# Inverse deviations as GpSimd powers, silu of z inside the rounds, normalising by ScalarE: the last two stages of a selective-scan and attention kernel

## What was changed

- Both stages: the inverse deviation of a chunk's tokens is `(var + 1e-5) ** -0.5`, an addition and a power by GpSimd on 128 x 4 elements, where ScalarE took a square root and VectorE a reciprocal.
- VectorE then computes `shift = -mean * inverse deviation` (one small instruction), and ScalarE normalises with `Identity(x * scale + bias)`. VectorE did this before with four `tensor_scalar` instructions a chunk.
- `phase3`: silu of z and the product for z move into the rounds, one chunk ahead; ScalarE loads one table (silu) and no square-root table.
- `phase3`: the steps of the rounds lie closer together, so there are two rounds fewer (`LAST` 7 to 5). `phase4` keeps its number of rounds.

```diff
-    LAST = 7
+    LAST = 5
...
         @block.gpsimd
+            def y_deviation(e):
+                pool.wait_ge(ymv_done, e + 1)
+                need(pool, yn_done, e - 1)
+                nc.gpsimd.tensor_scalar(yvar[:, :], ymv[:, e % 2, :, 1], EPS, None, ALU.add).then_inc(yvar_done, 1)
+                pool.wait_ge(yvar_done, e + 1)
+                nc.gpsimd.tensor_tensor(yr[:, e % 2, :], yvar[:, :], power[:, :], ALU.pow).then_inc(yr_done, 1)
...
-            for i in range(NCH + 3):
+            for i in range(NCH + 4):
+                if chunk(i):
+                    y_deviation(i)
                 if chunk(i + 1):
                     add_orders(i + 1)
                 if chunk(i - 3):
-                    e = i - 3
+                    deviation(i - 3)
+                if chunk(i - 1):
+                    e = i - 1
                     pool.wait_ge(silu_done, CT * (e + 1))
                     pool.wait_ge(aff_done, CT * (e + 1))
                     nc.gpsimd.tensor_tensor(gate[:, :, cols(e)], gate[:, :, cols(e)], aff[:, e % 2, :, :], ALU.mult
...
         @block.vector
+            def y_scale(e):
+                dve.wait_ge(yr_done, e + 1)
+                need(dve, yn_done, e - 1)
+                nc.vector.scalar_tensor_tensor(yshift[:, e % 2, :], ymv[:, e % 2, :, 0], -1.0, yr[:, e % 2, :], ALU.mult, ALU.mult
+                                               ).then_inc(yshift_done, 1)
...
             for i in range(NCH + LAST):
                 if chunk(i):
                     y_statistics(i)
-                if chunk(i - 1):
-                    y_normalise(i - 1)
-                if chunk(i):
                     y_aggregate(i)
-                if chunk(i - 4):
-                    residual(i - 4)
-                if chunk(i - 6):
-                    centre(i - 6)
-                if chunk(i - 5):
-                    statistics(i - 5)
-                    aggregate(i - 5)
+                    y_scale(i)
+                if chunk(i - 2):
+                    residual(i - 2)
+                if chunk(i - 3):
+                    statistics(i - 3)
+                    aggregate(i - 3)
+                    scale(i - 3)
...
         @block.scalar
-            for e in range(NCH):
+            def gate_silu(e):
                 for t in range(CT):
                     act.wait_ge(z_mm, CT * e + t + 1)
                     nc.scalar.activation(gate[:, t, cols(e)], pz[:, t, :], ACT.Silu, bias=keep["z_bias"][:, t:t + 1]
                                          ).then_inc(silu_done, 1)
-            nc.scalar.preload_act_table(ACT.Sqrt)
...
+            def normalise(e):
+                act.wait_ge(yshift_done, e + 1)
+                need(act, norm_mm, e - 1)
+                for j in range(4):
+                    last = nc.scalar.activation(yn[:, e % 2, j, :], y_rows[:, 4 * e + j, :], ACT.Identity,
+                                                bias=yshift[:, e % 2, j:j + 1], scale=yr[:, e % 2, j:j + 1])
+                last.then_inc(yn_done, 1)
...
+            gate_silu(0)
             for i in range(NCH + LAST):
...
                 if chunk(i):
+                    normalise(i)
+                if chunk(i + 1):
+                    gate_silu(i + 1)
+                if chunk(i - 1):
+                    affine(i - 1)
+                if chunk(i - 4):
+                    centre(i - 4)
...
         @block.tensor
+            project_z(0)
             for i in range(NCH + LAST):
+                if chunk(i + 1):
+                    project_z(i + 1)
+                if chunk(i):
+                    to_channels(i)
+                if chunk(i - 2):
+                    project_out(i - 2)
+                if chunk(i - 3):
+                    to_tokens(i - 3)
                 if chunk(i - 5):
+                    add_gram(i - 5)
```

In `phase4` the loops change so (`deviation`, `scale` and `normalise` are as in `phase3`):

```diff
         @block.gpsimd
-            for g in range(NCH):
+            for i in range(NCH + LAST):
+                if chunk(i):
+                    deviation(i)
+                if chunk(i - 5):
+                    finish(i - 5)
...
         @block.vector
             for i in range(NCH + LAST):
                 if chunk(i):
                     residual(i)
-                if chunk(i - 1):
-                    invert(i - 1)
-                    normalise(i - 1)
-                if chunk(i):
                     statistics(i)
                 if chunk(i - 3):
                     rectify(i - 3)
                 if chunk(i):
                     aggregate(i)
+                    scale(i)
                 if chunk(i - 3):
                     quantise_hidden(i - 3)
...
         @block.scalar
                 if chunk(i + 1):
                     split_att(i + 1)
                 if chunk(i):
-                    deviation(i)
+                    normalise(i)
```

More of the change, by code:

```diff
@@ L858, in phase3 @@
 def phase3(nc, a, late, ytok, keep, x1, rstd, att):
-    LAST = 7
+    LAST = 5
     TJ = L // 128
+    EPS = 1e-5
     ctx = ExitStack()
@@ L874, in phase3 @@
         ymv = sb("p3_ymv", [128, 2, 4, 2])
-        ysd = sb("p3_ysd", [128, 4])
         yr = sb("p3_yr", [128, 2, 4])
-        eps = sb("p3_eps", [128, 1])
+        yshift = sb("p3_yshift", [128, 2, 4])
+        yvar = sb("p3_yvar", [128, 4])
+        var = sb("p3_var", [128, 4])
+        power = sb("p3_power", [128, 4])
         bst = sb("p3_bst", [128, 4, 6])
         mv = sb("p3_mv", [128, 2, 4, 2])
-        tsd = sb("p3_tsd", [128, 4])
+        shift = sb("p3_shift", [128, 2, 4])
         gram = sb("p3_gram", [C + 1, C + 1])
@@ L900, in phase3 @@
         ymv_done = sem("p3_ymv_done")
-        ysd_done = sem("p3_ysd_done")
         yr_done = sem("p3_yr_done")
+        yshift_done = sem("p3_yshift_done")
+        yvar_done = sem("p3_yvar_done")
+        var_done = sem("p3_var_done")
+        power_set = sem("p3_power_set")
         yn_done = sem("p3_yn_done")
@@ L911, in phase3 @@
         mv_done = sem("p3_mv_done")
-        tsd_done = sem("p3_tsd_done")
         rstd_done = sem("p3_rstd_done")
+        shift_done = sem("p3_shift_done")
         xh_done = sem("p3_xh_done")
@@ L973, in add_orders, with deviation @@
                 nc.gpsimd.tensor_tensor(y_rows[:, part, :], y_rows[:, part, :], y_cols[:, part, :], ALU.add).then_inc(y_done, 1)
+            def y_deviation(e):
[4 more added lines that the diff above has]
+                nc.gpsimd.tensor_tensor(yr[:, e % 2, :], yvar[:, :], power[:, :], ALU.pow).then_inc(yr_done, 1)
+            def deviation(e):
+                pool.wait_ge(mv_done, e + 1)
+                nc.gpsimd.tensor_scalar(var[:, :], mv[:, e % 2, :, 1], EPS, None, ALU.add).then_inc(var_done, 1)
+                pool.wait_ge(var_done, e + 1)
+                nc.gpsimd.tensor_tensor(rstd[:, e, :], var[:, :], power[:, :], ALU.pow).then_inc(rstd_done, 1)
+            nc.gpsimd.memset(power[:, :], -0.5).then_inc(power_set, 1)
             add_orders(0)
-            for i in range(NCH + 3):
+            pool.wait_ge(power_set, 1)
+            for i in range(NCH + 4):
+                if chunk(i):
+                    y_deviation(i)
                 if chunk(i + 1):
@@ L1004, in y_aggregate @@
                 dve.wait_ge(yst_done, e + 1)
-                need(dve, yn_done, e - 1)
+                need(dve, yshift_done, e - 1)
                 for j in range(4):
@@ L1008, in y_aggregate @@
                 last.then_inc(ymv_done, 1)
-            def y_normalise(e):
-                dve.wait_ge(ysd_done, e + 1)
+            def y_scale(e):
+                dve.wait_ge(yr_done, e + 1)
                 need(dve, yn_done, e - 1)
[L1013 to L1019, removed]
+                nc.vector.scalar_tensor_tensor(yshift[:, e % 2, :], ymv[:, e % 2, :, 0], -1.0, yr[:, e % 2, :], ALU.mult, ALU.mult
+                                               ).then_inc(yshift_done, 1)
             def residual(e):
@@ L1030, in statistics @@
                 for j in range(4):
-                    last = nc.vector.bn_stats(bst[:, j, :], tokens(e)[:, j, :])
+                    last = nc.vector.bn_stats(bst[:, j, :], ptok[:, e % 2, j * C:(j + 1) * C])
                 last.then_inc(stats_done, 1)
@@ L1035, in aggregate @@
                 dve.wait_ge(stats_done, e + 1)
-                need(dve, xh_done, e - 1)
+                need(dve, shift_done, e - 1)
                 for j in range(4):
@@ L1039, in aggregate, with scale @@
                 last.then_inc(mv_done, 1)
-            def centre(e):
-                dve.wait_ge(tsd_done, e + 1)
-                nc.vector.reciprocal(rstd[:, e, :], tsd[:, :]).then_inc(rstd_done, 1)
+            def scale(e):
                 dve.wait_ge(rstd_done, e + 1)
[L1045 to L1049, removed]
+                need(dve, xh_done, e - 1)
+                nc.vector.scalar_tensor_tensor(shift[:, e % 2, :], mv[:, e % 2, :, 0], -1.0, rstd[:, e, :], ALU.mult, ALU.mult
+                                               ).then_inc(shift_done, 1)
             for i in range(NCH + LAST):
@@ L1099, in _ @@
```

(101 more changed lines are left out.)

4 lines of the change are left out of this document (removed).

## The computation

```python
y = y0 + y1.reshape(b, d, w, h).transpose(0, 1, 3, 2).reshape(b, d, L)
...
mu = y.mean(-1, keepdims=True)
var = ((y - mu) ** 2).mean(-1, keepdims=True)
y = (y - mu) * lax.rsqrt(var + 1e-05) * out_norm_w + out_norm_b
y = y * jax.nn.silu(z)
return y @ out_proj_w.T
...
x = x + _L0_conv_ref(_gn(x), ...)
t = _to_tokens(x)
t = t + _L1_attn_ref(_ln_t(t), ...)      # q k^T v per head, no softmax, then Wff
t = t + _L1_ffn_ref(_ln_t(t), ...)       # two linear layers in rounded 8-bit floats, relu between
```

## Where the time went without the edit

| | before |
|---|---|
| median of 3 runs | 1398.24 us |
| the profiled execution's own time | 1390.19 us |
| its span on the slowest core | 1388.4 us |
| VectorE, ScalarE, GpSimd, TensorE busy, whole span | 80%, 69%, 75%, 73% |
| first to last silu of `phase3` | 1205.35 to 1240.94 us |
| last step of `phase3`'s serial chain | 1331.51 us |
| mean granted clock of TensorE, whole span | 0.881 |

### Profiler output for the unedited kernel

How to read it: one execution, slowest core, us unless ns; L and a number is a source line. 1 busy time by engine, 2 the same in 40 slices (tenths; PEclk the granted TensorE clock), 3 DMA queues, 4 the chain that set the end, 5 groups by cost and what they waited for, 6 DMA issues and landing times. The chain is left out here.

```text
span 1388.4 us, 40931 instructions; the slowest of 8 cores (1374.2 to 1388.4 us)
## 1 busy us (share of the span) xinstructions
PE 1006.6 (73%) x17694; PEld 759.3 (55%) x17694; DVE 1117.4 (80%) x993; ACT 957.1 (69%) x1375; POOL 1045.9 (75%) x372
## 2 busy tenths in 40 slices
PE   4984027787878878787788777697777778564676
PEld 2331026675767766676666666575665656322364
DVE  3880059999999999999899999999899999225677
ACT  2447028797878888797788879788888889332124
POOL 0000059999999999999999999999999999024204
PEclk9998558999999999999989999999999999865766
DMA  3129986655556565746666585657647650580001
GB/s 70 45 61 294 266 179 142 148 119 140 127 115 152 123 152 117 165 116 139 121 143 156 140 157 141 163 137 158 154 112 155 147 125 14 109 151 0 1 1 46
DMA packets 140698, 173.51 MB, mean 125 GB/s; under 512 B 98694, under 2 KB 108646, under 8 KB 139238
## 3 DMA queue, kind: packets, MB, share of 16 engines
q1 hardware_dynamic: 139654, 160.41, 51.3%
q10 hardware_dynamic: 864, 10.49, 2.4%
HBM read 135.71 MB, written 35.13 MB: 123 GB/s over the span
## 5 line engine op out<-in xcount | busy, mean ns | idle before, releaser
L679 POOL TENSOR_TENSOR u<-dtx,reps 128x2048 f32<-128x2048 f32 x192 | 875.9, 4587 | 11.5 <-DMA reps<-rows 11.1
L727 DVE TENSOR_TENSOR_SCAN arena<-dA,state,u 128x1024 f32<-128x1024 f32 x288 | 656.7, 2331 | 35.5 <-POOL u L679 28.7
L803 PE MATMUL pT<-ident,arena 128*128 128x128 f32 x3072 | 480.4, 304 | 139.6 <-DVE arena L727 65.4
L752 ACT ACTIVATE dA<-dt,Aneg 128x1024 f32<-128x1024 f32 x384 | 431.8, 1125 | 167.5 <-DVE arena L727 139.0
L803 PEld LDWEIGHTS pT<-ident,arena 128*128 128x128 f32 x3072 | 403.8, 197 | 203.0 <-ACT hT L758 99.9
L758 ACT ACTIVATE hT<-pT 128x512 f32<-128x512 f32 x768 | 418.1, 595 | 45.4 <-PE pT L803 44.4
L816 PE MATMUL ybank<-hT,arena 128*32 128x64 f32 x12288 | 282.3, 229 | 121.4 <-ACT hT L758 93.7
L816 PEld LDWEIGHTS ybank<-hT,arena 128*32 128x32 f32 x12288 | 204.5, 114 | 190.0 <-ACT hT L758 128.2
L727 DVE TENSOR_TENSOR_SCAN arena<-dA,u 128x1024 f32<-128x1024 f32 x96 | 213.6, 2271 | 63.6 <-POOL u L679 59.1
L668 POOL TENSOR_TENSOR dtx<-dt,x 128x1024 f32<-128x1024 f32 x48 | 114.4, 2383 | 173.1 <-DMA x<-xs 173.1
L709 DVE TENSOR_TENSOR arena<-pmask,ccol 128x512 f32<-128x512 f32 x128 | 80.7, 671 | 0.8 <-PE ybank L816 0.8
(11 more groups left out here) (137 smaller groups left out, 593.8 us busy)
## 6 DMA issues: line engine op xcount, KB each, us to landing
reps<-rows SPq DMA_DIRECT2D x256, 256.0 KB, 7.7
dt<-dts SPq DMA_DIRECT2D x96, 256.0 KB, 4.8
x<-xs SPq DMA_DIRECT2D x96, 256.0 KB, 4.6
ytok<-yout SPq DMA_DIRECT2D x192, 64.0 KB, 3.4
dts<-arena ACTq DMA_DIRECT2D x4, 2048.0 KB, 28.2
yprev<-ytok SPq DMA_DIRECT2D x96, 64.0 KB, 3.6
xs<-p_by_rows SPq DMA_DIRECT2D x8, 384.0 KB, 3.0
xs<-arena SPq DMA_DIRECT2D x2, 1536.0 KB, 12.7
```

Of the source, the lines that this page charges most:

```text
L679: nc.gpsimd.tensor_tensor(u[:, P % UP, :, :], dtx2[:, X % 2, :].unsqueeze(1).broadcast_to([128, 2, SEG]), reps[:, rep_slot(step, j), :, :] ...
L727: nc.vector.tensor_tensor_scan(h[:, G % HQ, np, turn], dA[:, U % 2, turn], u[:, U // 2 % UP, U % 2, turn], state[:, col:col + 1] if step % ...
L752: nc.scalar.activation(dA[:, U % 2, :], dt2[:, X % DT_RING, :], ACT.Exp, scale=keep["Aneg"][:, col:col + 1]).then_inc(exp_done, 1)
L803: last = nc.tensor.transpose(pT[:, n % 2, m * 128:(m + 1) * 128], quad[:, 4 * b + m:NP * SEG:TB], keep["ident"][:, :])
```

## A guess before measuring

It took phase3 as bound by a chain between engines, the last stage by VectorE. The eighth normalising 10 us earlier plus 2 us net in the last stage gave 12 us gained; predicted 1386 us, 1374 to 1401.

## On the chip

Slower: a run takes 3.4% more time than it did.

The changed kernel takes 1444.66 us (median) beside 1398.8 us for the kernel before on the same chip: ratio 1.0338, 95% interval 1.0303 to 1.0373, so 3.4% or 46 us slower. The profiled execution's span is 1443.2 us on its slowest core, core 0.

What follows compares the result with a forecast made beforehand.

Steps and rivals of the forecast that it cites:

- The earlier start: First normalising of phase3 near 1219, 23.8 us earlier, since rounds start when chunk 0 is there; eighth only 10 us earlier.
- the price of the deviation on GpSimd: GpSimd's add and power with handovers take 0.8 us, about what square root and reciprocal cost, from a 197 ns operation.
- the strongest way to the other side: GpSimd's power takes some 2 us, twice a round on the chain; time ends near 1410; slower overall 0.18.
- the seven rounds: phase3, first to eighth normalising: 71 us, three short rounds of 5 to 10 us, then four of about 12.
- The five rounds behind them: phase3, behind the eighth normalising: five rounds cost about the 26 us that seven did.
- The hoped-for gain from a higher clock: TensorE's output product, 838 ns a matmul, may speed up with z's product in the rounds; hence the low end 1375.
- The last stage: VectorE is full, loses 10.4 us of normalising, gets a GpSimd wait in each of eight rounds: 2 us net gain.

## Looking back

### Why the prediction was wrong

The main cause of the loss is that the inverse deviations were put on GpSimd, in a chain that VectorE passes through twice a round. With the same small steps done by VectorE (a multiplication in place of the power, which leaves the inverse square root out) the kernel took 1384.52 us, a ratio of 0.9907 to the kernel before, where the change had 1.0338: 60 us, more than the whole loss of 46 us. What a power on VectorE would add to that was not measured. Each kernel was timed beside the kernel before on the same chip, and the savings in us are differences of these ratios, times the 1395 us of the kernel before.

Point by point:

- **The earlier start was right.** The forecast was that the first normalising would come 23.8 us earlier, because silu no longer runs ahead of the rounds. It came 21.5 us earlier (median over the cores, 41.0 to 19.5 us behind the stage's table load). With silu put ahead of the rounds again the kernel took 1450.64 us, 9 us more than the change, so the move by itself is a gain of about that size. The forecast kept 10 us of it, but had the waits for GpSimd in that sum too, so the agreement of the two sizes is partly luck.
- **The step that failed is the price of the deviation on GpSimd**, "add and power with their handovers as 0.8 us", about what the square root and the reciprocal cost. It was taken from a 197 ns copy of the same shape. Measured, VectorE waits 1.46 us from the end of its aggregate to the shift, of which the power takes 1.035 us. With a multiplication in its place (199 ns; the inverse square root left out) the kernel took 1419.11 us: the power's own time is worth 24 us. About 0.63 us of the wait remained there, for the addition and the hand-overs. The forecast gave the power as the strongest way to the other side, at some 2 us and an end near 1410: it priced the power at twice what it takes and still ended 35 us too low; the terms below were missing in it.
- **A cost had no term in the sum at all:** the shift behind the power. In the change, GpSimd's next long operation begins 0.06 us ahead of the shift, and the shift, 0.16 us by itself, lasts until that operation ends: 1.76 us behind the first power, 2.29 us behind the second. With the long operations held back until the shift was done, nothing else changed, both shifts took 0.16 us and the kernel 1425.37 us: 19 us. The forecast counted normalising on VectorE, which had been held up beside the gate product (3.27 us for 1.25), as removed, and did not ask what the small instruction in its place would meet. The Trainium skill, in "SBUF — State Buffer", section "Who interferes with whom", states that a VectorE instruction with two inputs in SBUF contends with a GpSimd instruction that reads SBUF, that the ports which the two share are an exclusive lock, and that the order of issue decides which of them waits. The trace agrees: the shift reads two tiles in SBUF and ends with GpSimd's operation, while statistics with one input took 1.14 us beside the gate product and 1.13 us without it.
- **ScalarE's order was not read.** The transposes write an accumulator that weight and bias of the chunk before must have read. The change puts these, and silu, behind the normalising: 2.71 us between the normalising and the first transpose in each round. With the normalising put last the kernel took 1427.14 us: 16 us.
- **So the seven rounds were mis-sized**: forecast 71 us from the first to the eighth normalising, measured 107.1 (57.6 before); a full round is 20.07 us, not 12. The five rounds behind them were forecast at the 26 us that seven had cost; measured 36.7. There the gate product stands behind the second deviation on GpSimd, and the output product waits 8.7 us for it (0.4 before); with the deviations on VectorE the wait is 0.0 and the stretch takes 20.8 us. The hoped-for gain from a higher clock did not come either: an output product took 999 ns, not 838, 5 us more in all.
- **The last stage was forecast to gain 2 us and lost 8.4** (62.1 to 70.5 us). VectorE got rid of the normalising, but the wait for GpSimd took its place: with a multiplication for the power that stretch took 64.3 us, with the small steps on VectorE 61.5 us. That last is only 0.6 us below the kernel before, so taking the normalising off VectorE was itself worth little there. With GpSimd's long operations behind the shift it took 68.6 us.

The savings of 19 us (long operations held back) and 16 us (normalising last) lie in separate links of one round: both edits together gave 1414.58 us, 28 us less than the change, where the two savings add up to 35 us. The intervals do not tell these apart, and full rounds in the profiles add up (20.1 us in the change, 17.0 and 17.2 with one edit, 13.7 with both). What is left of the 60 us beside the power's own time (24 us) and the shut-out shift (19 us), some 17 us, stays open in its parts: the additions and hand-overs, the output product's wait for the gate product, and about 0.8 us a round that holding back the long operations costs, since the gate product then ends later and the next addition waits for it. No run took one of these away alone.

ScalarE's normalising itself was a smaller term: four instructions on 192 elements take 1.86 us, VectorE's took 1.25 us when not held up. The Trainium skill, in "ScalarE: Activation LUTs", section "What ACT_TABLE_LOAD costs", gives 186 ns and 0.833 ns an element, 93 ns for each scale or bias that is a tile, and 93 ns of overlap; an estimate from that is 532 ns for one and 1.85 us for four. The trace agrees: 535 ns and 1.86 us.

### What to carry to other kernels

A small step moved to another engine costs the chain its duration there, both hand-overs, and whatever that engine starts next: write down what runs on both engines in the microsecond behind the hand-over. Moving work off the busiest engine gained nothing here, where the round is a chain through four engines and VectorE was then made to wait for GpSimd. When the order of an engine's steps changes, follow every buffer that a step frees, here one accumulator, to who waits for it, and every step that now stands behind a wait, here the gate product behind the second deviation.

### What the runs showed of the hardware that was not expected

- GpSimd's power of two 128x4 tiles takes 1035 ns, its multiplication of the same tiles 199 ns, and its addition of a constant to one such tile 227 ns (0.23 us in a row of the timeline).
- A VectorE instruction of 0.16 us that reads two tiles in SBUF took up to 2.29 us, to the end of a GpSimd operation that had begun 0.06 us ahead; statistics on one tile took 1.14 us beside such an operation and 1.13 us without it. In the kernel before, four normalisings on one tile took 3.27 us beside the gate product and 1.25 us without it, so two tiles are not the only case.
